# A four-layer graph network on one Trainium2 core: layer 0's node stage rewritten with preloaded operands, one block-diagonal product and grouped softmax

## The chip, the cores and the metric

The program runs on one core of one Trainium2 chip. The time is the device time of one execution in microseconds (us), as the median of several runs. Engine names are those of the profile: PE is the matrix engine (PEld its weight load), DVE the vector engine, ACT the scalar engine, POOL the gpsimd engine and SP the engine that issues most loads and stores. A name with a q behind it (SPq) is that engine's sequencer.

## The reference

Four graph layers run one after the other on 6,250 nodes of 64 values with 206,250 sorted edges; each adds its result to x and normalises the row. The change touches layer 0 alone, for which the reference is, cut to what matters:

```python
h_low  = relu(segment_sum(w_low[:, None]  * (x @ W_low)[src],  dst))
h_high = relu(segment_sum(w_high[:, None] * (x @ W_high)[src], dst))
h_mlp  = relu(x @ W_mlp)
feats  = concatenate([h_low @ av_low, h_high @ av_high, h_mlp @ av_mlp], axis=1)
att    = softmax(sigmoid(feats) @ att_vec / 3.0, axis=1)
out    = 3.0 * (att[:, 0:1] * h_low + att[:, 1:2] * h_high + att[:, 2:3] * h_mlp)
x      = layernorm(x + out)
```

The kernel sums weighted rows of x over the edges first and multiplies by the weights afterwards.

## The kernel before, in words

Nodes are padded to 49 tiles of 128, in seven blocks of seven tiles (`TB = 7`, `z.NB = 7`). `k.x` holds all nodes in SBUF for the whole program, loaded by `setup` (L127). `k.acc0` holds the weighted sums of layer 0, turned: partitions 0 to 63 carry the low branch, 64 to 127 the high one, and a column is a node.

Layer 0 has three stages. `placing` handles most edges in a grid and fills most of `k.acc0`. `layer0_rest`, the list stage, handles the edges that the grid did not hold: 51 bodies, in each of which SP loads 128 x 9 rows of edges (L717) and clears parts of two tables in DRAM for later layers (L719, L720), POOL issues nine gathers of x rows (L740), DVE scales them and builds one-hot matrices (L799 to L813), PE sums them by destination (L773) and DVE adds the sums into `k.acc0` (L825). POOL waits in each body for the rows, and in the middle of a body for PE (`through`). At the stage's end PE turns the degree row (L785).

`layer0_nodes`, the node stage, takes its turn after a barrier of all engines. SP loads seven constants (L899 to L904), then for each block a slice of x turned (`xt`, L907) and a slice of x (`xb`, L910), each into one buffer. For each block ACT copies a slice of `k.acc0` (L928); PE multiplies per tile three times, low, high and own (L954 to L956), into one PSUM tile of three banks; ACT rectifies it into `h` (L932). DVE multiplies by the attention vectors and reduces (L967, L969); ACT takes the sigmoid (L937); DVE computes three logits in seven small instructions (L974 to L983); ACT takes the exponential (L939); DVE makes the shares (L986 to L992), mixes the three branches and x (L994 to L1003) and normalises with `norm_vector` (L838 to L860), which waits for ACT's square root (L865) in the middle. DVE runs the blocks in a hardware loop, one block after the other; every buffer exists once. Layer 1 begins with another barrier.

The engines' programs are written out by hand in blocks of one function for each engine and meet in semaphores alone. A stage ends at a barrier of all engines, so nothing of the node stage runs beside the list stage.

Of the kernel before, what the change touches and what calls it, by code (L numbers as in the profile page):

```python
# [4 lines left out]
P = 128  # L5
# [6 lines left out]
D = 64  # L12
# [7 lines left out]
TB = 7  # L20
# [656 lines left out]

def layer0_rest(nc, z, k, a):
    NBK = z.NBK
    with ExitStack() as ctx:  # L680
# [28 lines left out]
        with nc.Block() as block:  # L709
            @block.sync  # L710
            def _(sp):
                sp.dma_start(deg[:, :], a["deg_w_d"].rearrange("(a n) -> a n", a=1)).then_inc(deg_in, 16)

# [154 lines left out]
def layer0_nodes(nc, z, k, a):  # L868

    with ExitStack() as ctx:  # L870
        sb, ps, sem = make(nc, ctx)
        w_low = sb("W_low", [P, D])
        w_high = sb("W_high", [P, D])
        w_mlp = sb("W_mlp", [D, D])
        av = sb("av", [P, 3 * D])
        att_vec = sb("att_vec", [P, 9])
        xb = sb("xb", [P, TB, D])
        xt = sb("xt", [D, TB * P])
        agg = sb("agg", [P, TB * P])
        h = sb("h", [P, TB, 3 * D])  # L880
        hp = sb("hp", [P, TB, 3 * D])
        f3 = sb("f3", [P, TB, 3])
        g3 = sb("g3", [P, TB, 3])
        l9 = sb("l9", [P, TB, 9])
        m1 = sb("m1", [P, TB])
        y = sb("y", [P, TB, D])
        s = sb("s", [P, 3 * TB])
        pb = ps("branches", [P, 3, 512])
        consts_in, x_in, staged, mm, relu, feats, sig, logit, expd, eps_in, eps_out, done = (
            sem(n) for n in ("consts_in", "x0_in", "staged", "branches_ready", "relu_ready", "feats_ready",  # L890
                             "sigmoid_ready", "logits_ready", "exp_ready", "var_ready", "std_ready", "x1_ready"))
        xt_in = sem("xt_in")
        blocks = sem("blocks_through")
        xv = a["x"].rearrange("(b t p) d -> b p t d", p=P, t=TB)
        with nc.Block() as block:

            @block.sync
            def _(sp):
                sp.dma_start(w_low[0:D, :], a["L0_gnn_W_low"]).then_inc(consts_in, 16)  # L899
                sp.dma_start(w_high[D:P, :], a["L0_gnn_W_high"]).then_inc(consts_in, 16)  # L900
                sp.dma_start(w_mlp[:, :], a["L0_gnn_W_mlp"]).then_inc(consts_in, 16)
                for n, w in enumerate((a["L0_gnn_av_low"], a["L0_gnn_av_high"], a["L0_gnn_av_mlp"])):
                    sp.dma_start(av[:, n * D:(n + 1) * D], w.rearrange("d a -> a d").to_broadcast([P, D])).then_inc(consts_in, 16)
                sp.dma_start(att_vec[:, :], a["L0_gnn_att_vec"].rearrange("(a i) j -> a (i j)", a=1).to_broadcast([P, 9])).then_inc(consts_in, 16)  # L904

                def load_turned(b):
                    sp.dma_start(xt[:, :], a["xT"][:, at(b, TB * P)]).then_inc(xt_in, 16)  # L907

                def load(b):
                    sp.dma_start(xb[:, :, :], xv[at(b)].rearrange("b p t d -> (b p) t d")).then_inc(x_in, 16)  # L910
                load_turned(0)
                load(0)
                with sp.Fori(0, z.NB - 1) as b:
                    sp.wait_ge(mm, b + 1)
                    sp.sem_inc(blocks, 1)
                    load_turned(b + 1)
                    sp.wait_ge(done, b + 1)
                    sp.sem_inc(blocks, 1)
                    load(b + 1)
                sp.wait_ge(blocks, 2 * (z.NB - 1))  # L920

            @block.scalar
            def _(act):
                sc = nc.scalar

                def stage(b):

                    sc.activation(agg[:, :], k.acc0[:, at(b, TB * P)], ACT.Copy).then_inc(staged, 1)  # L928

                def block_(b, more):  # L930
                    act.wait_ge(mm, b + 1)
                    sc.activation(h[:, :, :].rearrange("p t (j d) -> p j t d", d=D),  # L932
                                  pb[:, :, 0:TB * D].rearrange("p j (t d) -> p j t d", d=D), ACT.Relu).then_inc(relu, 1)
                    if more:
                        stage(b + 1)
                    act.wait_ge(feats, b + 1)
                    sc.activation(g3[:, :, :], f3[:, :, :], ACT.Sigmoid).then_inc(sig, 1)  # L937
                    act.wait_ge(logit, b + 1)
                    sc.activation(g3[:, :, :], f3[:, :, :], ACT.Exp, scale=1.0 / 3.0).then_inc(expd, 1)  # L939
                    norm_scalar(nc, act, s, b, eps_in, eps_out)  # L940
                stage(0)
                over_blocks(act, z.NB, block_)

            @block.tensor
            def _(pe):
                pe.wait_ge(consts_in, 16 * 7)
                with pe.Fori(0, z.NB) as b:
                    pe.wait_ge(staged, b + 1)
                    pe.wait_ge(xt_in, b * 16 + 16)
                    for t in range(TB):  # L950

                        col = slice(t * P, (t + 1) * P)
                        o = slice(t * D, (t + 1) * D)
# [4 lines left out]
                    pe.wait_ge(relu, b + 1)  # L958

            @block.vector  # L960
            def _(dve):
                v = nc.vector
                dve.wait_ge(consts_in, 16 * 7)
                with dve.Fori(0, z.NB) as b:

                    dve.wait_ge(relu, b + 1)
                    v.tensor_tensor(hp[:, :, :], h[:, :, :], av[:, :].unsqueeze(1).to_broadcast([P, TB, 3 * D]), ALU.mult)  # L967
                    dve.drain()
                    v.tensor_reduce(f3[:, :, :].rearrange("p t j -> p (t j)"),  # L969
                                    hp[:, :, :].rearrange("p t (j d) -> p (t j) d", d=D), AX, ALU.add).then_inc(feats, 1)  # L970

                    dve.wait_ge(sig, b + 1)
                    for i in range(3):
                        v.tensor_tensor(l9[:, :, i * 3:(i + 1) * 3], g3[:, :, i:i + 1].to_broadcast([P, TB, 3]),  # L974
                                        att_vec[:, i * 3:(i + 1) * 3].unsqueeze(1).to_broadcast([P, TB, 3]), ALU.mult)
                    dve.drain()
                    v.tensor_tensor(f3[:, :, :], l9[:, :, 0:3], l9[:, :, 3:6], ALU.add)
                    dve.drain()
                    v.tensor_tensor(f3[:, :, :], f3[:, :, :], l9[:, :, 6:9], ALU.add)
                    dve.drain()  # L980
                    v.tensor_reduce(m1[:, :], f3[:, :, :], AX, ALU.max)
                    dve.drain()
                    v.tensor_tensor(f3[:, :, :], f3[:, :, :], m1[:, :].unsqueeze(2).to_broadcast([P, TB, 3]),  # L983
                                    ALU.subtract).then_inc(logit, 1)
                    dve.wait_ge(expd, b + 1)
                    v.tensor_reduce(m1[:, :], g3[:, :, :], AX, ALU.add)  # L986
                    dve.drain()
                    v.reciprocal(m1[:, :], m1[:, :])
                    dve.drain()
                    v.tensor_scalar(m1[:, :], m1[:, :], 3.0, None, ALU.mult)  # L990
                    dve.drain()
                    v.tensor_tensor(g3[:, :, :], g3[:, :, :], m1[:, :].unsqueeze(2).to_broadcast([P, TB, 3]), ALU.mult)  # L992
                    dve.drain()
                    v.tensor_tensor(hp[:, :, :].rearrange("p t (j d) -> p (t j) d", d=D),  # L994
                                    h[:, :, :].rearrange("p t (j d) -> p (t j) d", d=D),
                                    g3[:, :, :].rearrange("p t j -> p (t j)").unsqueeze(2).to_broadcast([P, TB * 3, D]), ALU.mult)
                    dve.drain()
                    dve.wait_ge(x_in, b * 16 + 16)
                    v.tensor_tensor(y[:, :, :], xb[:, :, :], hp[:, :, 0:D], ALU.add)
                    dve.drain()  # L1000
                    v.tensor_tensor(y[:, :, :], y[:, :, :], hp[:, :, D:2 * D], ALU.add)
                    dve.drain()
                    v.tensor_tensor(y[:, :, :], y[:, :, :], hp[:, :, 2 * D:3 * D], ALU.add)  # L1003
                    norm_vector(nc, dve, k, y, s, b, eps_in, eps_out, done)
# [1799 lines left out]
```

## Time and profile before

| | us |
|---|---|
| median of 3 runs | 7302.02 (7299.49 to 7302.56) |
| the profiled execution's own time | 7307.13 |
| its span, first to last instruction | 7305.5 |
| list stage, from its first load to the last edge work | 2354 to 2961 |
| turning of the degree row | 2961 to 2983 |
| node stage of layer 0 | 2983 to 3109 |
| PE / DVE / POOL busy over the span | 68% / 72% / 60% |

The profile is one execution on the chip. Its span starts at the first instruction; 1.6 us of the execution's own time lie outside it. A timeline row has the start, the duration, the engine, the line, the operation, the operands, the count and in brackets the idle time of the engine before it with what ended that. A row of groups has the count, then busy time, the mean of one in ns, then idle time before it. A row of the view by windows has the stretch, its length, the busy time and count of PE, PEld, DVE, ACT and POOL, then the granted PE clock as a share of 2.4 GHz, the DMA share and GB/s.

### The profile page before, as it was taken

What the parts mean: (1) busy time and instruction counts of PE and PEld (TensorE: products, weight loads), DVE (VectorE), ACT (ScalarE), POOL (GpSimd) and SP (SyncE); (2) the same over time, 40 slices, a digit from 0 to 9 for tenths busy, and PEclk for the clock granted to TensorE, in tenths of its full rate; (3) what the DMA queues carried; (4) which work ended last, traced back from release to release, by engine and by line L of the source; (5) the groups of instructions that cost most, each with busy time, mean ns of one, the idle gap of its engine ahead of it and who ended that gap; (6) DMA issues with size and microseconds to landing.
All of it is one profiled execution on the core that took longest, in us unless ns stands there. A gap on an engine that the chain in (4) does not pass through costs nothing. (4 is left out here: it accounts for less than half of the span.)

```text
span 7305.5 us, 137290 instructions
## 1 busy us (share of the span) xinstructions
PE 4935.3 (68%) x48309; PEld 4218.9 (58%) x48310; DVE 5231.2 (72%) x9018; ACT 1639.5 (22%) x3235; POOL 4364.8 (60%) x4139
## 2 busy tenths in 40 slices
PE   2666666666654444447764399999957788787877
PEld 1444444444443333446653399999946666666665
DVE  5888888888886555546656666666657888888882
ACT  0222221222211111312223200000023444444443
POOL 3777777777775777037765255555306666666650
PEclk8777777777777666567776699999958988888995
DMA  3332233322332666121123111111114333333330
GB/s 112 114 118 104 104 109 105 121 104 104 108 105 63 143 141 139 21 64 29 29 59 102 21 26 26 25 27 26 19 29 134 106 106 110 101 106 110 109 84 9
DMA packets 385052, 597.54 MB, mean 82 GB/s; under 512 B 154735, under 2 KB 314531, under 8 KB 369635
## 3 DMA queue, kind: packets, MB, share of 16 engines
q1 hardware_dynamic: 241258, 470.49, 20.4%
q0 software_dynamic: 132896, 116.77, 7.5%
q8 instruction: 318, 5.21, 0.3%
q10 hardware_dynamic: 10454, 4.04, 0.2%
q14 instruction: 126, 1.03, 0.0%
HBM read 517.19 MB, written 211.55 MB: 100 GB/s over the span
## 5 line engine op out<-in xcount | busy, mean ns | idle before, releaser
L321 POOL DMA_INDIRECT pay_d<-row,place x1632 | 1710.3, 1048 | 598.0 <-issue 575.4
L419 PE MATMUL win<-onehot,val 128*128 128x128 f32 x4998 | 800.2, 323 | 388.3 <-DVEq L532 388.2
L419 PEld LDWEIGHTS win<-onehot,val 128*128 128x128 f32 x4998 | 723.0, 229 | 469.1 <-DVEq L532 414.9
L1823 POOL DMA_INDIRECT g_x<-xg_d,g_row x459 | 582.6, 1269 | 611.7 <-PE g_win L1843 409.4
L1843 PE MATMUL g_win<-g_hot,y_part 128*128 128x128 bf16 x14994 | 861.7, 220 | 120.5 <-DVE g_hot L1892 100.0
L1843 PEld LDWEIGHTS g_win<-g_hot,y_part 128*128 128x128 bf16 x14994 | 855.6, 99 | 124.7 <-DVE g_hot L1892 103.1
L2247 POOL DMA_INDIRECT m_from_src<-from_src_d,m_row x459 | 527.6, 1150 | 648.8 <-issue 373.3
L394 PE MATMUL pair<-hot_hi,hot_lo 128*128 128x392 bf16 (+3 forms) x1632 | 270.6, 325 | 522.3 <-DVE hot_hi L464 522.3
L2250 POOL DMA_INDIRECT m_from_dst<-from_dst_d,m_row x459 | 525.2, 1144 | 139.9 <-issue 136.8
L1167 POOL DMA_INDIRECT sorted_d<-s_row,s_place x459 | 444.6, 969 | 221.8 <-issue 127.7
L394 PEld LDWEIGHTS pair<-hot_hi,hot_lo 128*128 128x128 bf16 x1632 | 184.1, 120 | 644.8 <-DVE hot_hi L464 319.5
L740 POOL DMA_INDIRECT r_x<-in_x,r_row x459 | 436.9, 952 | 187.2 <-issue 136.0
L336 ACT ACTIVATE hot<-onehot 128x896 bf16<-128x896 f32 x357 | 333.9, 951 | 757.4 <-DVEq L532 757.4
L525 DVE TENSOR_TENSOR onehot<-near_dve,drel 128x896 f32<-128x896 f32 x357 | 389.2, 1090 | 159.5 <-PE deg L423 143.3
L2300 PE MATMUL m_win<-m_hot,m_parts 128*128 128x128 bf16 x2499 | 376.1, 244 | 131.6 <-DVE m_parts L2437 131.6
L773 PE MATMUL r_win<-r_onehot,r_val 128*128 128x160 f32 x918 | 228.4, 433 | 337.4 <-DVEq L801 337.4
L2297 PE MATMUL m_win<-m_hot,m_parts 128*128 128x128 bf16 x2499 | 384.9, 245 | 102.3 <-issue 102.3
L2279 PE MATMUL m_pre<-m_w_four,m_ea_t 96*128 96x192 f32 (+1 forms) x1428 | 449.4, 398 | 0.0
L773 PEld LDWEIGHTS r_win<-r_onehot,r_val 128*128 128x128 f32 x918 | 212.9, 296 | 363.4 <-DVEq L801 360.8
L1892 DVE TENSOR_TENSOR g_hot<-iota,g_drel 128x896 bf16<-128x896 f32 x364 | 374.4, 1086 | 62.9 <-PE g_win L1843 51.9
L2419 DVE TENSOR_TENSOR m_hot<-m_near_dve,m_drel 128x896 bf16<-128x896 f32 x361 | 390.5, 1082 | 14.4 <-PE m_win L2297 14.4
L2283 PEld LDWEIGHTS m_pre<-m_q_win,m_hot_t 128*128 128x128 bf16 x7497 | 334.6, 101 | 85.5 <-issue 14.1
(431 smaller groups left out, 11012.3 us busy)
## 6 DMA issues: line engine op xcount, KB each, us to landing
m_hot_t<-drow_d SPq DMA_DIRECT2D x52, 1568.0 KB
scan_d<-in_none SPq DMA_DIRECT2D x51, 1034.2 KB
lo_row<-lo_d SPq DMA_DIRECT2D x51, 1024.0 KB, 4.9
m_grid<-pay_d SPq DMA_DIRECT2D x52, 882.0 KB
pay_d<-in_fill SPq DMA_DIRECT2D x51, 882.0 KB
grid<-pay_d SPq DMA_DIRECT2D x51, 882.0 KB, 5.0
pay_d<-in_fill SPq DMA_DIRECT2D x51, 648.0 KB
row<-in_pay SPq DMA_DIRECT2D x51, 576.0 KB
```

What stands on the lines that cost most here:

```text
L321: pool.indirect_dma_start(a["pay_d"][:, :], bass.IndirectOffsetOnAxis(ap=place[j][:, c:c + 1], axis=0), row[j][:, c, :], None).then_inc(ro ...
L394: last = mm(pair[h][:, q, c * NT:BK * NT].rearrange("p (n s) -> p n s", s=NT), hot_lo[:, e, :], hot_hi[:, e, :].unsqueeze(1).to_broadcast( ...
L419: mm(win[:, :], val[u % 2][:, s, :], onehot[u % 2][:, s, :], start=(u == 0 and s == 0), stop=(u == NS - 1 and s == SUB - 1))
L740: pool.indirect_dma_start(xs[j][:, c, :], None, a["x"][:, :], bass.IndirectOffsetOnAxis(ap=row[j][:, c, AT_SRC:AT_SRC + 1].bitcast(i32), a ...
L773: mm(win[j][:, :], val[j][:, c, :], onehot[j][:, c, :], start=(c == 0), stop=(c == SC - 1))
L1167: pool.indirect_dma_start(a["sorted_d"][:, :], bass.IndirectOffsetOnAxis(ap=place[j][:, c:c + 1], axis=0), row[j][:, c, :], None).then_inc ...
L1823: pool.indirect_dma_start(xs[j][:, c, :], None, a["xg_d"][:, :], bass.IndirectOffsetOnAxis(ap=row[j][:, c, AT_SRC:AT_SRC + 1].bitcast(i32) ...
L1843: last = mm(win[:, h, 0:W], k.y[q][:, t, h * P:(h + 1) * P], hot[u][:, s, :], start=(t == 0 and q == 0), stop=(t == NT - 1 and q == 2))
L2247: pool.indirect_dma_start(ps_x[j][:, c, :], None, a["from_src_d"][:, :], bass.IndirectOffsetOnAxis(ap=row[j][:, c, AT_SRC:AT_SRC + 1].bitc ...
L2250: pool.indirect_dma_start(qs_x[j][:, c, :], None, a["from_dst_d"][:, :], bass.IndirectOffsetOnAxis(ap=row[j][:, c, AT_DST:AT_DST + 1].bitc ...
L2279: mm(out[:, first * D:(first + size) * D], ea_t[u % 2][0:size * F, o:o + P], w_four[0:size * F, 0:size * D], start=True, stop=False)
L2419: v.tensor_tensor(hot[u][:, :, :], numbers.unsqueeze(1).to_broadcast([P, SUB, W]), drel[j][:, u * SUB:(u + 1) * SUB].unsqueeze(2).to_broad ...
```

## The change

A new function `layer0` opens buffers that both stages of layer 0 share: the whole of x turned (`k.xt`, 64 x 6272), the weights and attention vectors. SP of the list stage loads them at its head, ahead of the first edge rows. The node stage loads nothing.

W_low and W_high become the two diagonal blocks of one 128 x 128 matrix `k.w_both`, whose other two blocks DVE clears at the head of the node stage. One product per tile of `k.acc0` itself with `k.w_both` gives both branches; ACT's copy of the slice is gone. PSUM holds two blocks at a time. `h` exists for all seven blocks. The softmax runs for blocks 0 to 2 and then 3 to 6 at once, the square root for blocks 0 to 4 and 5 to 6. x is read and written in `k.x` itself, the square moves from DVE to ACT, and subtracting the mean becomes one instruction with its scaling. All loops of the stage are written out; DVE and ACT take the blocks' parts in a fixed interleaved order. The core of the diff:

```diff
@@ layer0_rest, SP
                 sp.dma_start(deg[:, :], a["deg_w_d"].rearrange("(a n) -> a n", a=1)).then_inc(deg_in, 16)
+                sp.dma_start(k.w_both[0:D, 0:D], a["L0_gnn_W_low"]).then_inc(k.l0_in, 16)
+                sp.dma_start(k.w_both[D:P, D:P], a["L0_gnn_W_high"]).then_inc(k.l0_in, 16)
+                sp.dma_start(k.w_mlp[:, :], a["L0_gnn_W_mlp"]).then_inc(k.l0_in, 16)
...
+                sp.dma_start(k.xt[:, :], a["xT"]).then_inc(k.l0_in, 16)
@@ layer0_nodes, ACT
-                    sc.activation(agg[:, :], k.acc0[:, at(b, TB * P)], ACT.Copy).then_inc(staged, 1)
...
+                def rectify(b):
                     act.wait_ge(mm, b + 1)
+                    for half, (t0, t1_) in enumerate(halves):
+                        sc.activation(h[:, b * TB + t0:b * TB + t1_, 0:2 * D], both[b % 2 * 2 + half][:, 0:t1_ - t0, :], ACT.Relu).then_inc(relu, 1)
+                    sc.activation(h[:, tiles_of(b), 2 * D:3 * D], own[b % 2], ACT.Relu).then_inc(relu, 1)
...
+                def square(b):
+                    act.wait_ge(y_ready, b + 1)
+                    sc.activation(sq[b % 2][:, :, :], nodes_of(b), ACT.Square).then_inc(sq_ready, 1)
@@ layer0_nodes, PE
-                pe.wait_ge(consts_in, 16 * 7)
-                with pe.Fori(0, z.NB) as b:
-                    pe.wait_ge(staged, b + 1)
-                    pe.wait_ge(xt_in, b * 16 + 16)
+                pe.wait_ge(k.l0_in, 16 * 8)
+                pe.wait_ge(zeros_set, 2)
+                for b in range(NB):
+                    wait(pe, relu, 3 * (b - 1))
...
-                        nc.tensor.matmul(pb[:, 0, o], agg[0:D, col], w_low[0:D, :], start=True, stop=True)
-                        nc.tensor.matmul(pb[:, 1, o], agg[D:P, col], w_high[D:P, :], start=True, stop=True)
-                        last = nc.tensor.matmul(pb[:, 2, o], xt[:, col], w_mlp[:, :], start=True, stop=True)
+                        nc.tensor.matmul(both[b % 2 * 2 + i // 4][:, i % 4, :], k.acc0[:, col], k.w_both[:, :], start=True, stop=True)
+                        last = nc.tensor.matmul(own[b % 2][:, i, :], k.xt[:, col], k.w_mlp[:, :], start=True, stop=True)
@@ layer0_nodes, DVE
+                    dve.wait_ge(relu, 3 * b + 3)
+                    v.tensor_tensor(hp[:, :, :], h[:, tiles_of(b), :], k.av[:, :].unsqueeze(1).to_broadcast([P, TB, 3 * D]), ALU.mult)
...
+                    v.tensor_tensor(x, x, hp[:, :, 0:D], ALU.add)
+                    v.tensor_tensor(hp[:, :, D:2 * D], hp[:, :, D:2 * D], hp[:, :, 2 * D:3 * D], ALU.add)
+                    dve.drain()
+                    v.tensor_tensor(x, x, hp[:, :, D:2 * D], ALU.add)
+                    dve.drain()
+                    v.tensor_reduce(mean[:, :], x, AX, ALU.add)
+                    dve.drain()
+                    v.scalar_tensor_tensor(out=x, in0=mean[:, :].unsqueeze(2).to_broadcast([P, TB, D]), scalar=-1.0 / D, in1=x,
+                                           op0=ALU.mult, op1=ALU.add).then_inc(y_ready, 1)
...
+                    dve.wait_ge(sq_ready, b + 1)
+                    v.tensor_reduce(var[:, tiles_of(b)], sq[b % 2][:, :, :], AX, ALU.add)
```

DVE's parts have names: `weigh` is L967 and L969 as before, `logits` L974 to L983, `shares` L986 to L992, `mix` the product with the shares, the additions and the mean, `spread` the sum of squares, `scale` the last multiplication. Their order is: weigh 0, 1, 2; logits of the first group; weigh 3; shares of the first group; mix 0; weigh 4; mix 1; spread 0; weigh 5; mix 2; spread 1; weigh 6; spread 2; logits and shares of the second group; mix 3, 4; spread 3; mix 5; spread 4; variances of blocks 0 to 4; mix 6; spread 5; scale 0 to 4; spread 6; variances and scale of blocks 5 and 6.

SP at the head of the list stage, before (the first row waits for the barrier; `counts_i` is the number of rounds):

```order
67 L710 UNCONDITIONAL_BRANCH [waits barrier_Pool_Activation_PE_DVE_SP_release]
68 L712 DMA r_deg<-deg_w_d 1x6432
69 L663 TENSOR_LOAD counts_i
70 L663 ISA x2
74 L717 ISA [waits r0_free]
75 L717 DMA r_row<-pay_d 128x324
77 L719 DMA scan_d<-in_none 1344x197
```

And now, with the eight loads (`x_turned` is `k.xt`):

```order
68 L725 DMA r_deg<-deg_w_d 1x6432
69 L726 DMA w_both<-in_L_gnn_W_low 64x64
70 L727 DMA w_both<-in_L_gnn_W_high 64x64
71 L728 DMA W_mlp<-in_L_gnn_W_mlp 64x64
72 L730 DMA av<-in_L_gnn_av_low 128x64
73 L730 DMA av<-in_L_gnn_av_high 128x64
74 L730 DMA av<-in_L_gnn_av_mlp 128x64
75 L731 DMA att_vec<-in_L_gnn_att_vec 128x9
76 L732 DMA x_turned<-in_xT 64x6272
77 L663 TENSOR_LOAD counts_i
82 L737 ISA [waits r0_free]
83 L737 DMA r_row<-pay_d 128x324
```

The first load of edge rows, `r_row`, stood second on SP and now stands behind the eight loads, on the same queue.

ACT in the node stage, the body for one block as it was:

```order
233 L932 ACTIVATE h<-branches 128x3x7x64 [waits branches_ready]
234 L937 ACT_TABLE_LOAD
235 L937 ACTIVATE g<-f 128x21 [waits feats_ready]
236 L939 ACT_TABLE_LOAD
237 L939 ACTIVATE g<-f 128x21 [waits logits_ready]
238 L865 ACT_TABLE_LOAD
239 L865 ACTIVATE s<-s 128x7 [waits var_ready]
```

And the same engine in the second half of the stage now, from block 6's rectifying on:

```order
242 L927 ACTIVATE h<-both 128x4x128 [waits branches_ready]
243 L927 ACTIVATE h<-both 128x3x128
244 L928 ACTIVATE h<-own 128x7x64
245 L942 ACTIVATE sq<-x_nodes 128x448 [waits l0_y_ready]
246 L933 ACT_TABLE_LOAD
247 L933 ACTIVATE g<-f 128x84 [waits feats_ready]
248 L938 ACT_TABLE_LOAD
249 L938 ACTIVATE g<-f 128x84 [waits logits_ready]
250 L942 ACTIVATE sq<-x_nodes 128x448 [waits l0_y_ready] x3
251 L947 ACT_TABLE_LOAD
252 L947 ACTIVATE std<-var 128x35 [waits l0_var_ready]
```

A block had three table loads in its row; the whole stage now has five, and each rectifying is three instructions.

## Rows read from the trace of the kernel before

**Rows 1.** View by windows: the list stage, then the node stage.

```profile
2354.00:2961.00 607.00, 268.46 (x1071) 221.93 (x1071) 341.61 (x614) 71.54 (x51) 436.94 (x459) 0.68 0.68 134
...
2983.00:3109.00 126.00, 43.62 (x294) 42.30 (x294) 84.16 (x175) 54.18 (x62) 0.00 (x0) 0.50 0.11 27
```

**Rows 2.** View of waits, list stage, POOL: total us, times, longest us.

```profile
POOL r_x L740 <- issue: 136.0, 446, 0.4
...
POOL r_x L740 <- DMA r_row<-pay_d: 48.7, 5, 47.5
```

**Rows 3.** Timeline at the head of the list stage.

```profile
2353.57 0.26 SPq L712 DMA_DIRECT2D r_deg<-deg_w_d  x1
...
2355.41 0.39 SPq L717 DMA_DIRECT2D r_row<-pay_d  x1
...
2357.97 0.17 DVE L805 CAST r_dst_f<-r_row 128x9 f32<-128x9 int32 x1 [1.64 <-DMA r_row<-pay_d]
...
2358.61 1.00 POOL L740 DMA_INDIRECT r_x<-in_x,r_row  x1 [47.51 <-DMA r_row<-pay_d]
```

**Rows 4.** Timeline at the head of the node stage.

```profile
2983.01 0.54 SPq L899 DMA_DIRECT2D W_low<-in_L_gnn_W_low  x1
...
2986.92 0.47 SPq L907 DMA_DIRECT2D xt<-in_xT  x1
...
2990.91 0.47 PE L954 MATMUL branches<-W_low,agg 64*128 64x64 f32 x1 [8.46 <-DMA xt<-in_xT]
...
2997.18 1.29 ACT L932 ACTIVATE h<-branches 128x1344 f32<-128x1344 f32 x1 [11.88 <-PE branches L956]
...
2998.50 1.56 DVE L967 TENSOR_TENSOR hp<-h,av 128x1344 f32<-128x1344 f32 x1 [15.81 <-ACT h L932]
```

**Rows 5.** Timeline of DVE, last block of the node stage.

```profile
3102.78 0.62 DVE L1001 TENSOR_TENSOR y<-y,hp 128x448 f32<-128x448 f32 x1
3103.47 0.63 DVE L1003 TENSOR_TENSOR y<-y,hp 128x448 f32<-128x448 f32 x1
...
3108.03 0.62 DVE L859 TENSOR_TENSOR x_nodes<-y,s 128x448 f32 x1 [0.17 <-issue]
```

**Rows 6.** View of groups by form, node stage.

```profile
L967 DVE TENSOR_TENSOR hp<-h,av 128x1344 f32<-128x1344 f32 x7 | 10.9, 1558 | 24.6 <-ACT h L932 24.6
L969 DVE TENSOR_REDUCE f<-hp 128x21 f32<-128x1344 f32 x7 | 10.9, 1555 | 0.5
...
L845 DVE TENSOR_REDUCE s<-y 128x7 f32<-128x448 f32 x7 | 4.3, 620 | 0.5
...
L974 DVE TENSOR_TENSOR l<-g,att_vec 128x21 f32<-128x21 f32 x21 | 2.5, 177 | 2.0 <-ACT g L937 2.0
L939 ACT ACTIVATE g<-f 128x21 f32<-128x21 f32 x7 | 1.6, 223 | 1.1 <-DVE f L983 0.6
```

**Rows 7.** View by windows: layer 3's node stage, then two stretches of the grid stage.

```profile
7160.00:7180.00 20.00, 20.00 (x71) 13.87 (x70) 6.54 (x14) 6.00 (x9) 0.00 (x0) 0.50 0.00 0
2320.00:2324.00 4.00, 3.63 (x15) 3.15 (x16) 2.35 (x4) 1.90 (x2) 0.00 (x0) 0.50 0.01 2
2328.00:2332.00 4.00, 3.96 (x30) 2.85 (x28) 3.81 (x6) 0.96 (x2) 0.00 (x0) 1.00 0.00 0
```

**Rows 8.** Timeline of PE in the grid stage, first stretch of rows 7.

```profile
2320.37 3.33 PE L419 MATMUL win<-onehot,val 128*128 128x128 f32 x14 [24.69 <-DVEq L532]
```

**Rows 9.** View of DMA issues: KB of each, median us from issue to landing.

```profile
xg_d<-xg SPq DMA_DIRECT2D x1, 1666.0 KB, 12.0
xt<-in_xT SPq DMA_DIRECT2D x7, 224.0 KB, 3.2
...
x_nodes<-in_x SPq DMA_DIRECT2D x1, 0.2 KB, 39.9
```

**Rows 10.** Timeline of layer 3's first edge load and its first reader.

```profile
5488.08 0.37 SPq L2211 DMA_DIRECT2D m_hot_t<-drow_d  x1
...
5494.71 1.85 DVE L2461 TENSOR_SCALAR m_hot_t<-m_hot_t,iota_p 128x6272 bf16<-128x6272 bf16 x1 [9.93 <-DMA m_hot_t<-drow_d]
```

More of the change, by code:

```diff
@@ L675, in sec_view, with layer0 @@
     return a["pay_d"][z.grid_rows:z.grid_rows + z.sec_rows, :].rearrange("(n p c) w -> n p (c w)", p=P, c=SC)
+def layer0(nc, z, k, a):
+    with ExitStack() as ctx:
+        sb, ps, sem = make(nc, ctx)
+        k.xt = sb("x0_turned", [D, z.NP])
+        k.w_both = sb("w_both", [P, P])
+        k.w_mlp = sb("W_mlp", [D, D])
+        k.av = sb("av", [P, 3 * D])
+        k.att_vec = sb("att_vec", [P, 9])
+        k.l0_in = sem("l0_consts_in")
+        layer0_rest(nc, z, k, a)
+        layer0_nodes(nc, z, k, a)
 def layer0_rest(nc, z, k, a):
@@ new lines, in layer0_nodes @@
+        h = sb("h", [P, NT, 3 * D])
+        hp = sb("hp", [P, TB, 3 * D])
+        f3 = sb("f3", [P, NT, 3])
+        g3 = sb("g3", [P, NT, 3])
+        l9 = sb("l9", [P, NT, 9])
+        m1 = sb("m1", [P, NT])
+        sq = [sb(f"sq0{b}", [P, TB, D]) for b in range(2)]
+        mean = sb("mean0", [P, TB])
+        var = sb("var0", [P, NT])
+        std = sb("std0", [P, NT])
+        both = [ps(f"both{b}", [P, 4, P]) for b in range(4)]
+        own = [ps(f"own{b}", [P, 512])[:, 0:TB * D].rearrange("p (t d) -> p t d", d=D) for b in range(2)]
@@ new lines, in _ @@
+                rectify(0)
+                rectify(1)
+                rectify(2)
+                squash(0)
+                rectify(3)
+                raise_(0)
+                rectify(4)
+                square(0)
+                rectify(5)
+                square(1)
+                rectify(6)
+                square(2)
+                squash(1)
+                raise_(1)
+                square(3)
+                square(4)
+                square(5)
+                root(0)
+                square(6)
@@ L962, in _ @@
                 v = nc.vector
[L963 to L967, printed above, removed]
-                    dve.drain()
[L969 to L975, printed above, removed]
-                    dve.drain()
-                    v.tensor_tensor(f3[:, :, :], l9[:, :, 0:3], l9[:, :, 3:6], ALU.add)
+                v.memset(k.w_both[0:D, D:P], 0.0).then_inc(zeros_set, 1)
@@ L978, in _, with logits @@
+                def logits(i):
+                    lo, hi = groups[i][0] * TB, groups[i][1] * TB
+                    count, tiles = hi - lo, slice(lo, hi)
+                    dve.wait_ge(sig, i + 1)
+                    for n in range(3):
+                        v.tensor_tensor(l9[:, tiles, n * 3:(n + 1) * 3], g3[:, tiles, n:n + 1].to_broadcast([P, count, 3]),
+                                        k.att_vec[:, n * 3:(n + 1) * 3].unsqueeze(1).to_broadcast([P, count, 3]), ALU.mult)
                     dve.drain()
-                    v.tensor_tensor(f3[:, :, :], f3[:, :, :], l9[:, :, 6:9], ALU.add)
+                    v.tensor_tensor(f3[:, tiles, :], l9[:, tiles, 0:3], l9[:, tiles, 3:6], ALU.add)
@@ new lines, in _ @@
+                weigh(0)
+                weigh(1)
+                weigh(2)
+                logits(0)
+                weigh(3)
+                shares(0)
+                mix(0)
+                weigh(4)
+                mix(1)
+                spread(0)
+                weigh(5)
+                mix(2)
+                spread(1)
+                weigh(6)
+                spread(2)
+                logits(1)
+                shares(1)
+                mix(3)
+                mix(4)
+                spread(3)
@@ L1007, in layer1 @@
+                mix(5)
+                spread(4)
+                variances(0)
+                mix(6)
+                spread(5)
+                scale(0)
+                spread(6)
+                variances(1)
+                scale(1)
+                dve.drain()
 def layer1(nc, z, k, a):
```

140 lines of the change are left out of this document (64 added, 76 removed).

## The prediction

> **What bounds the kernel now.** I read the view by windows first, to find the two stages that the change touches [rows 1]: the list stage takes 607 us and the node stage 126 us, under 2% of the execution. Only these can move. Then I read who holds each stage.
>
> In the list stage POOL is busy for 436.94 us [rows 1] and idle for another 136.0 us between its own gathers, in 446 pieces of 0.4 us at most that end on nothing but issue [rows 2]. Together that is 573 of the 607 us: POOL issues 459 gathers without a break, some 1.25 us apart. It waits for edge rows 48.7 us, of which 47.5 are the one wait before its first gather [rows 2]. So the stage is as long as POOL's chain of gathers, and whatever delays the first gather delays the end by as much. The first gather starts 0.64 us after the first reader of `r_row` (2358.61 against 2357.97), 3.2 us after SP issued that load at 2355.41 [rows 3].
>
> In the node stage DVE is busy 84.16 of 126 us and POOL does nothing [rows 1]. At its head everybody waits: the loads begin at 2983.01, PE starts at 2990.91 when `xt` has landed, ACT rectifies at 2997.18, DVE starts at 2998.50 [rows 4]. From there to DVE's last end, 3108.03 + 0.62 = 3108.65 [rows 5], DVE runs seven blocks in 110.15 us, 15.7 a block, of which 12.0 (84.16 / 7) are work. Waiting for ACT's `h` takes 24.6 us in all, 15.8 of them at the head [rows 4, 6]; the rest is mostly gaps of 0.07 us between an instruction and the one that needs its result (3102.78 + 0.62 against 3103.47 [rows 5]) and three short meetings with ACT in a block. DVE sets the end of this stage.
>
> **The change part by part: DVE's work.** Weighing a block stays 1.558 + 1.555 and two gaps, 3.27 us [rows 6]; seven make 22.9. Mixing: one product of the same 1344 elements (1.56), two additions that don't depend on each other, a third, a reduction of 0.62 and the combined subtraction, which no row shows. I take it as one addition, 0.63: the least would be 0.62 as a reduction, the most the two instructions that it replaces, 0.17 more, which over seven blocks is 1.2 us. With four gaps that is 1.56 + 4 x 0.63 + 0.62 + 0.3 = 5.0, seven times 34.9 [rows 5, 6]. The reduction of the squares, 0.70 with its gap: 4.9. The last scaling, 0.55 to 0.63: 4.0. The logits are seven small instructions and the shares four, which took 0.18 at 21 elements [rows 6]; at 63 and 84 I take 0.25 each with the gap, so 22 of them 5.5, where before it was 77. Variances and reciprocals: 4 x 0.25 = 1. The sum is 73.2 us of DVE in a row.
>
> Meetings with ACT: a sigmoid cost 2.0 / 7 = 0.29 us of waiting [rows 6]. Two of these, one exponential (the other has a block's weighing over it) and one square root come to about 1.5. The table loads stand ahead of the waits in ACT's order and DVE's weighing covers them; rectifying no longer needs one.
>
> **PE and the head.** With all operands in place PE starts after the barrier and two tiny clears by DVE, at about 2983.3 instead of 2990.91. A block took 2997.18 - 2990.91 = 6.27 us [rows 4]. Per tile PE ran low and high side by side and own behind them; now it runs the block-diagonal product and own one behind the other, also two. The new shape, 128 x 128 with 128 columns in float32, took 3.33 / 14 = 0.24 us a pass at 1.2 GHz [rows 8], so with two passes each a tile costs 0.85 to 0.9 us and a block 6.0 to 6.3: no gain in PE's rate. Its first block ends at 2989.6. Rectifying in three parts costs 1.29 and two more starts of about 0.2 (0.223 for 21 elements [rows 6]), 1.7. DVE starts at 2991.3, 7.2 us earlier.
>
> DVE weighs the first three blocks before anything else, 3.27 each, while PE delivers one in 6.0: it waits 2.7 twice, and about 0.8 more for block 3 behind the sigmoid, 6.3 in all. From then on PE is ahead. The end is 2991.3 + 73.2 + 1.5 + 6.3 = 3072.3 instead of 3108.65: **36.3 us less**.
>
> **The list stage pays.** SP now issues eight loads between `r_deg` and `r_row`. The same eight took from 2983.01 to 2986.92 + 0.47 = 2987.39, 4.4 us [rows 4]. SP issues nothing else then, and POOL, DVE and PE all wait for `r_row` there; no work covers it. If the transfers ran side by side, the delay would be these 4.4 us, the lower end. But the last of the eight, x turned, is 64 x 6272 x 4 bytes = 1568 KB. The nearest row is a load of 1568 KB that was read 6.63 us after its issue [rows 10]. Issued at 2353.9 + 3.9 = 2357.8, it lands at 2364.4. `r_row` stands behind it on the same queue. A load behind others does land later: the first `xt`, behind seven small loads, came 4.0 us after its issue, where the median is 3.2 [rows 4, 9]. I add 0.6 for its 162 KB and 0.64 for POOL: first gather at 2365.7, **7.0 us later**. The upper end is the store of 1666 KB that took 12.0 us [rows 9]: 2369.8 plus the same 1.2 is 12.4 us later. I take 7.0, the row with the same bytes in the same direction.
>
> The Trainium skill, "DMA: Bandwidth & Descriptors", section on queues, rings and completion order, says that each DMA engine consumes the descriptors of one ring in order. No run here shows yet whether `r_row` waits for all of x turned; by the page the delay would be the 7.0, without it the 4.4.
>
> Everything that was hidden in the node stage goes: seven loads of `xt` and of `xb` lay behind DVE's chain, except the first (in the 7.2 us), and ACT's copies beside PE. They give nothing more.
>
> **Sum.** -36.3 + 7.0 = -29.3. The profiled execution took 7307.13 us of its own time (span 7305.5), so 7277.8 for that one; its own time is 5.1 above the median. From the median 7302.0 that is **7273**.
>
> **Rivals.** First, PE's clock rises to 2.4 GHz. It was at 0.50, 1.2 GHz, in the whole node stage [rows 1]. For a rise: in the grid stage, with the same full 128 x 128 shape, the clock was 0.50 in one stretch and 1.00 eight microseconds later, PE having been busy for most of it [rows 7]. Against: layer 3's node stage had PE busy for 20.00 of 20 us with products of 65 rows and the clock stayed at 0.50 [rows 7]; half of the new products still use 64 rows. With the rise a block costs 3.1 us from the second on, DVE hardly waits (-6.3) and starts up to 1 us earlier: 7266. The Trainium skill, "TensorE: Matmul & The Clock Gate", Part 1, has sustained activity release the throttle; by it this rival would be the rule, and the row of layer 3 does not agree with it.
>
> Second, the blocks don't overlap as drawn. ACT keeps one order: rectifying of blocks 5 and 6 stands behind squares of blocks 0 and 1. If DVE finds `h` late for every block by ACT's 1.7 us, or has as much from the squares, it pays 7 x 1.7 = 12: 7285. Against: squares are wanted a whole weighing later than they can start.
>
> Third, slower: x turned lands as slowly as the load of all of x at the program's start, 39.9 us after its issue [rows 9]; the KB in that row are those of one piece, the load is 1568 KB. Then `r_row` and POOL start at 2357.8 + 39.9 + 1.2 = 2398.9, 40.3 late, and the end is 40.3 - 36.3 = 4 us later than before: 7306. The turning point is a landing 36 us after issue. Against: that load moved pieces of 256 bytes beside three other large loads, x turned has rows of 25 KB and an idle machine.
>
> **Chances and range.** Forecast 0.50, clock 0.33, no overlap 0.11, slow load 0.04, something else 0.02. The bounds of the load (4.4 to 12.4) put the forecast between 7270 and 7278, the clock's case between 7263 and 7271. I take 7260 to 7284: both cases with 3 us for what is rounded, and most of the third. A measurement of this kernel can tell 0.2%, 14.6 us, from no change; that is 7287.4. Faster by more: 0.91 (the first two, most of the third); within: 0.07; slower by more: 0.02.
>
> **What would show it.** In the changed profile: PE of the node stage starts under 1 us after the barrier; DVE's `hp` starts 8 us after it; the stage lasts some 90 us instead of 126; DVE waits for `h` about 14 us in all, 8 at the head and twice 2.7 behind it; granted clock 0.50. In the list stage POOL's first gather comes 12.1 us after the issue of `r_deg` (2358.61 - 2353.57 = 5.0 before, and 7.0), and its later waits stay as they are. The forecast is wrong if POOL's gathers get gaps, if the first gather moves by over 13 us, or if DVE's busy time in the node stage isn't near 70 us.

## The result, and the profile after

| | us |
|---|---|
| change, median of 20 runs | 7289.53 (7279.53 to 7298.10) |
| before, median of 20 runs beside them | 7304.98 (7297.67 to 7309.76) |
| ratio | 0.9978, 95% interval 0.9971 to 0.9985 |
| the changed kernel's profiled span | 7286.1 (before 7305.5) |

The change makes the kernel 15.4 us faster, 0.2%. The direction is the forecast's; the size is about half of the 29.3 us forecast, and 7289.5 lies above the range, 7260 to 7284. The kernel before was 3.0 us slower in these runs than in those that the forecast started from (7304.98 against 7302.02); the change lies above the range also when this is taken off. Both stages deviate. I measure both from the issue of `r_deg`, the first instruction of the list stage on SP, because its place in the span moves by several us between executions of the same code: 2353.57 before, 2349.32 in the change, 2347 to 2358 in the experiments.

| from the traces, us | before | forecast | change |
|---|---|---|---|
| `r_deg` to POOL's first gather | 5.04 | 12.1 | 16.73 |
| `r_deg` to the node stage's start | 629.44 | 636.4 | 640.70 |
| node stage, to the next stage's first product | 126.19 | 89.9 | 102.07 |
| both together | 755.63 | 726.3 | 742.77 |

So -29.3 became -12.9: the node stage gave back 12.2 us of its 36.3, and the list stage cost 11.3 instead of 7.0. The rest of the median's 15.4, some 2.5 us, is no more than the runs scatter.

**The node stage.** The view by windows of the changed kernel, the whole stage and then three parts of it, answers to [rows 1]:

```profile
2989.50:3092.00 102.50, 65.71 (x196) 48.91 (x196) 67.32 (x99) 21.63 (x39) 0.00 (x0) 0.50 0.00 0
2990.00:3000.00 10.00, 9.54 (x29) 7.18 (x30) 0.22 (x2) 0.08 (x1) 0.00 (x0) 0.50 0.01 2
3000.00:3020.00 20.00, 20.00 (x61) 14.87 (x61) 6.23 (x4) 4.07 (x9) 0.00 (x0) 0.50 0.00 0
3020.00:3057.00 37.00, 36.17 (x108) 26.86 (x108) 29.57 (x39) 9.26 (x18) 0.00 (x0) 0.50 0.00 1
```

DVE's work fell to 67.32 us. PE, though, issues a third fewer passes than before (196 against 294) and is busy for longer (65.71 against 43.62). It hardly rests until its last product at 3056, and between 3000 and 3020 DVE has work for 6.23 us only. The timeline of ACT and DVE in the same stage shows a block every 9.38 us (2999.92, 3009.30), where [rows 4] had 6.27:

```profile
2999.92 0.98 ACT L927 ACTIVATE h<-both 128x512 f32<-128x512 f32 x2 [39.88 <-PE own L979]
...
3001.45 1.56 DVE L992 TENSOR_TENSOR hp<-h,av 128x1344 f32<-128x1344 f32 x1 [11.13 <-ACT h L928]
...
3009.30 0.98 ACT L927 ACTIVATE h<-both 128x512 f32<-128x512 f32 x2 [7.96 <-PE own L979]
...
3010.75 1.56 DVE L992 TENSOR_TENSOR hp<-h,av 128x1344 f32<-128x1344 f32 x1 [6.11 <-ACT h L928]
```

The view of groups by form adds DVE's waits up: 29.0 us for `h`, where the forecast had 14.3. It also names an oddity on PE's weight loads: those of the own product stand 11.0 us idle behind nothing but issue.

```profile
L979 PEld LDWEIGHTS own<-W_mlp,x_turned 64*128 64x128 f32 x98 | 24.5, 310 | 11.0 <-issue 11.0
L992 DVE TENSOR_TENSOR hp<-h,av 128x1344 f32<-128x1344 f32 x7 | 10.9, 1559 | 29.1 <-ACT h L928 29.0
...
L1045 DVE SCALAR_TENSOR_TENSOR x_nodes<-mean,x_nodes 128x448 f32<-128x448 f32 x7 | 4.4, 625 | 0.5
```

In the timeline of PE a tile's two products, each of two passes, start 0.70 and 0.62 us after the one before, 1.34 for a tile (2990.46, 2991.16, 2991.78, 2992.50):

```profile
2990.46 0.77 PE L978 MATMUL both<-w_both,acc 128*128 128x128 f32 x2 [1.10 <-DVE w_both L986]
2991.16 0.69 PE L979 MATMUL own<-W_mlp,x_turned 64*128 64x64 f32 x2
2991.78 0.79 PE L978 MATMUL both<-w_both,acc 128*128 128x128 f32 x2
2992.50 0.69 PE L979 MATMUL own<-W_mlp,x_turned 64*128 64x64 f32 x2
```

**The list stage.** Its head in the timeline answers to [rows 3]:

```profile
2349.32 0.26 SPq L725 DMA_DIRECT2D r_deg<-deg_w_d  x1
...
2353.56 0.47 SPq L732 DMA_DIRECT2D x_turned<-in_xT  x1
2355.82 0.36 SPq L737 DMA_DIRECT2D r_row<-pay_d  x1
...
2365.18 0.17 DVE L825 CAST r_dst_f<-r_row 128x9 f32<-128x9 int32 x1 [13.47 <-DMA r_row<-pay_d]
...
2366.05 1.00 POOL L760 DMA_INDIRECT r_x<-in_x,r_row  x1 [58.55 <-DMA r_row<-pay_d]
```

`r_row` is issued 4.66 us later than before, counted from `r_deg` (6.50 against 1.84), as forecast, but its reader starts 9.36 us after the issue instead of 2.56. The view of DMA issues gives x turned 11.4 us to landing, so it lands at 2364.96, and the rows are read 0.22 us behind that:

```profile
x_turned<-in_xT SPq DMA_DIRECT2D x1, 1568.0 KB, 11.4
```

From there POOL's chain runs as it did; the view of waits has the same short gaps as [rows 2] and one longer first wait:

```profile
POOL r_x L760 <- issue: 137.4, 451, 0.3
POOL r_x L760 <- DMA r_row<-pay_d: 59.5, 4, 58.6
```

### The profile page after: what moved, and what is told of

The parts are those of the page before. It is cut to its first block and busy times, and to the rows that moved or that the text cites. A ratio compares the mean times of both kernels' runs of the same rounds, so it can differ in the third digit from the quotient of the medians.

```text
span 7286.1 us, 136760 instructions
## 1 busy us (share of the span) xinstructions
PE 4954.8 (68%) x48211; PEld 4220.9 (58%) x48212; DVE 5215.9 (72%) x8941; ACT 1607.8 (22%) x3212; POOL 4366.9 (60%) x4139
```

## The experiments

Two questions stood open: why a tile costs PE 1.34 us and not 0.85, and what `r_row` waits for. For the first there were three theories: (A) each switch between a product over 128 rows and one over 64 costs time; (B) the block-diagonal product is slow by itself; (C) the change of PSUM bank between the products costs it. The first four runs share 10 runs of before (median 7302.95), the last four 12 (7303.5), and each ratio is against these. The change itself was not run again beside them and the medians scatter by several us, so a difference from the change is read from the lengths of the stages in the traces.

### Own products behind the block-diagonal ones

```diff
                         nc.tensor.matmul(both[b % 2 * 2 + i // 4][:, i % 4, :], k.acc0[:, col], k.w_both[:, :], start=True, stop=True)
+                    for i in range(TB):
+                        t = b * TB + i
+                        col = slice(t * P, (t + 1) * P)
                         last = nc.tensor.matmul(own[b % 2][:, i, :], k.xt[:, col], k.w_mlp[:, :], start=True, stop=True)
```

> Edit: in each block PE runs the seven block-diagonal products first, then the seven own products, instead of one after the other tile by tile. All else is the change. In the change a block takes PE 9.38 us, 1.34 per tile (0.72 for the block-diagonal product, 0.62 for own) at 1.2 GHz. Theory A, PE loses the overlap of a weight load with the product before it at every switch between products of 128 rows and of 64 rows: only two switches are left in a block, a block takes 6.0 to 6.7 us, the node stage 87 to 90 us instead of 102, the time falls by 12 to 15 us against the change. Theory B, the 128 x 128 block-diagonal product is slow by itself, 0.72 us: a block takes 7 x 0.72 + 7 x 0.43 = 8.0 us or more, the node stage 95 us or more. Theory C, any change of the PSUM bank from product to product costs: as A, but then the next run stays slow.

Measured: 7268.8 us, ratio 0.9952 (0.9935 to 0.9968); node stage 82.8. The timeline of PE now has two switches in a block instead of fourteen:

```profile
2994.39 3.33 PE L978 MATMUL both<-w_both,acc 128*128 128x128 f32 x14 [1.10 <-DVE w_both L989]
2997.65 3.25 PE L982 MATMUL own<-W_mlp,x_turned 64*128 64x64 f32 x14
3000.82 3.29 PE L978 MATMUL both<-w_both,acc 128*128 128x128 f32 x14
3004.05 1.77 PE L982 MATMUL own<-W_mlp,x_turned 64*128 64x64 f32 x14
```

The first block took 3000.82 - 2994.39 = 6.43 us for the same 28 passes that took 9.38. Neither product is slow by itself, at 128 rows or at 64: B falls. The twelve switches that went are worth 2.95 / 12 = 0.246 us each. From the fourth row on the passes take half: the clock rose, as the view by windows shows. That is why the stage is shorter than the 87 to 90 us expected; no theory had the rise.

```profile
2993.00:3001.00 8.00, 6.90 (x31) 6.50 (x31) 0.43 (x3) 0.07 (x1) 0.00 (x0) 0.50 0.01 2
3001.00:3009.00 8.00, 8.00 (x55) 7.65 (x56) 4.74 (x4) 2.76 (x6) 0.00 (x0) 0.82 0.00 0
3009.00:3017.00 8.00, 8.00 (x66) 7.55 (x66) 7.03 (x11) 5.69 (x10) 0.00 (x0) 1.00 0.01 2
```

### Own product over 128 rows

The order stays, tile by tile; x turned and W_mlp get 64 more rows of zeros, so that all products have 128 rows.

```diff
-        k.xt = sb("x0_turned", [D, z.NP])
+        k.xt = sb("x0_turned", [P, z.NP])
-        k.w_mlp = sb("W_mlp", [D, D])
+        k.w_mlp = sb("W_mlp", [P, D])
...
+                v.memset(k.xt[D:P, :], 0.0)
+                v.memset(k.w_mlp[D:P, :], 0.0)
```

> Edit: the own product gets 128 rows too: x turned and its weights lie in tiles of 128 partitions whose lower 64 are cleared by DVE at the head of the list stage, where it waits. The order tile by tile stays. Theory A (switches between 64 and 128 rows cost): all products are of one kind, a pass takes about 0.24 us, a tile 0.95, a block 6.0 to 6.7 us, the node stage 88 to 91 us. Theory B (the block-diagonal product is slow by itself) and theory C (change of the PSUM bank): a block stays at 9.4 us or gets slower, the node stage stays at 102 us.

Measured: 7276.32 us, ratio 0.9959 (0.9945 to 0.9973); node stage 81.1. In the timeline of PE a tile costs 0.86 us (3004.04 to 3004.90) at the same clock:

```profile
3003.16 0.77 PE L980 MATMUL both<-w_both,acc 128*128 128x128 f32 x2 [1.10 <-DVE w_both L988]
3003.72 0.53 PE L981 MATMUL own<-W_mlp,x_turned 128*128 128x64 f32 x2
3004.04 0.74 PE L980 MATMUL both<-w_both,acc 128*128 128x128 f32 x2
3004.58 0.53 PE L981 MATMUL own<-W_mlp,x_turned 128*128 128x64 f32 x2
3004.90 0.74 PE L980 MATMUL both<-w_both,acc 128*128 128x128 f32 x2
...
3010.22 0.44 PE L980 MATMUL both<-w_both,acc 128*128 128x128 f32 x2
```

Bank and order are those of the change, so C falls too. What differs is the number of rows alone: seven tiles of 0.855 are 5.98 us, and (9.38 - 5.98) / 14 = 0.243 us a switch agrees with the 0.246 above. It is a mean of two directions: from the block-diagonal product to own 0.72 us in the change against 0.54 here, back 0.62 against 0.32. The clock rose here too, at the start of the second block (the last row), so the stage undercuts the 88 to 91 us expected. The weight loads show where the time goes. Their timeline first for the change, then for this kernel:

```profile
2990.43 0.50 PEld L978 LDWEIGHTS both<-w_both,acc 128*128 128x128 f32 x2 [1.15 <-issue]
2991.16 0.50 PEld L979 LDWEIGHTS own<-W_mlp,x_turned 64*128 64x128 f32 x2 [0.23 <-issue]
2991.78 0.50 PEld L978 LDWEIGHTS both<-w_both,acc 128*128 128x128 f32 x2
```

```profile
3003.51 0.55 PEld L981 LDWEIGHTS own<-W_mlp,x_turned 128*128 128x128 f32 x2
3003.94 0.55 PEld L980 LDWEIGHTS both<-w_both,acc 128*128 128x128 f32 x2
3004.37 0.55 PEld L981 LDWEIGHTS own<-W_mlp,x_turned 128*128 128x128 f32 x2
```

Here the load for the own product starts 0.21 us ahead of that product (3003.51 against 3003.72), beside the passes before it; in the change both start at 2991.16. So at a switch of rows the load starts only with its product, and its time lies bare; what holds it back the rows do not show. The Trainium skill, "TensorE: Matmul & The Clock Gate", Part 2, the step on weight loads, has them pulled ahead of running products when the row groups don't conflict or when they go to the background buffer. By the second of these alone a switch would cost nothing; the trace agrees among products of one kind and disagrees at a switch.

### Three products of 64 rows, as before

```diff
-                        nc.tensor.matmul(both[b % 2 * 2 + i // 4][:, i % 4, :], k.acc0[:, col], k.w_both[:, :], start=True, stop=True)
+                        nc.tensor.matmul(both[b % 2 * 2][:, i, :], k.acc0[0:D, col], k.w_both[0:D, 0:D], start=True, stop=True)
+                        nc.tensor.matmul(both[b % 2 * 2 + 1][:, i, :], k.acc0[D:P, col], k.w_both[D:P, D:P], start=True, stop=True)
```

> Edit: the block-diagonal product is undone: low and high are again two products of 64 rows each, straight from the sums of the list stage, each branch in a PSUM bank of its own, with the preloaded weights; ACT rectifies the three banks in three instructions. Everything else of the change stays (preloading, grouped softmax, interleaved blocks). Theory A and theory B: a block takes what it took before the change, 6.0 to 6.3 us, and the node stage falls from 102 to 87 or 88 us, the time by 14 us against the change. Theory C (change of bank): a block stays near 9 us.

Measured: 7271.65 us, ratio 0.9958 (0.9942 to 0.9975); node stage 86.9. ACT's timeline has a block every 5.97 us:

```profile
2995.87 0.98 ACT L927 ACTIVATE h<-both 128x448 f32<-128x448 f32 x2 [37.06 <-PE own L980]
...
3001.84 0.98 ACT L927 ACTIVATE h<-both 128x448 f32<-128x448 f32 x2 [4.56 <-PE own L980]
```

ACT rectifies the two branches in two instructions of 448 elements here. The rest of the change with the old products is 15.1 us better in this stage than the change: the block-diagonal product, mixed with the own one, is the loss. No clock helped here: it stayed at 0.50, in this window with PE fully busy, and DVE waits 14.2 us for `h`, the forecast's own figure.

```profile
3000.00:3020.00 20.00, 20.00 (x144) 20.00 (x142) 12.51 (x19) 7.56 (x14) 0.00 (x0) 0.50 0.00 1
```

### The eight loads at the end of the list stage, in two places

First behind SP's last edge rows and clears:

```diff
                 over_rounds(sp, z, k, body)
                 sp.dma_start(a["drel_d"][NR * NBK].rearrange("p s -> (p s)"), a["far"][0, 0:P * z.NT]).then_inc(cleared, 16)
+                sp.dma_start(k.w_both[0:D, 0:D], a["L0_gnn_W_low"]).then_inc(k.l0_in, 16)
...
+                sp.dma_start(k.xt[:, :], a["xT"]).then_inc(k.l0_in, 16)
```

> Edit: the eight loads of layer 0's node stage move on SP from the head of the list stage to its end, behind the last rows and clears (about 2912 us of 2961). In the change POOL's first gather comes 16.7 us after the issue of the degree row, where it was 5.0 before. Theory A, the loads delay the stage only because the first edge rows are issued behind them and land behind x turned: the first gather comes 5.0 us after the degree row again, POOL's chain has no new gaps, the list stage is 11 to 12 us shorter than in the change and the whole time 11 to 12 us less. Theory B, the stage pays for the 1.6 MB wherever they stand, because the last gathers then land later: the gain at the head is given back at the end, the time stays within 4 us of the change.

Measured: 7281.87 us, ratio 0.9972 (0.9960 to 0.9985). The first gather is back at 5.1 us after `r_deg`, but the node stage starts 633.5 after it, 4.1 later than before. That lies between the two expectations. SP runs ahead of the others, so the load was issued while POOL's last gathers were still running. It took 18.0 us, and the timeline has DVE waiting for gathered rows right behind it:

```profile
2911.98 0.47 SPq L743 DMA_DIRECT2D x_turned<-in_xT  x1
...
2932.24 0.75 DVE L831 TENSOR_TENSOR r_val<-r_x,r_near_dve 128x576 f32<-128x576 f32 x1 [10.60 <-DMA r_x<-in_x,r_row]
...
2945.75 0.76 DVE L831 TENSOR_TENSOR r_val<-r_x,r_near_dve 128x576 f32<-128x576 f32 x1 [4.42 <-DMA r_x<-in_x,r_row]
```

The same two waits in the kernel before:

```profile
2933.50 0.75 DVE L811 TENSOR_TENSOR r_val<-r_x,r_near_dve 128x576 f32<-128x576 f32 x1 [7.73 <-DMA r_x<-in_x,r_row]
...
2947.96 0.75 DVE L811 TENSOR_TENSOR r_val<-r_x,r_near_dve 128x576 f32<-128x576 f32 x1 [5.36 <-DMA r_x<-in_x,r_row]
```

Only the first of them grew, by 2.9 us, not both as the next expectation says. From `r_deg` DVE passes it 4.9 us later than before (584.8 against 579.9), and the stage ends 4.1 later.

Then the loads stand one step later, behind the store of `deg_d`, where the gathers are over and PE turns the degree row for 21 us:

```diff
                 sp.dma_start(a["deg_d"].rearrange("(a n) -> a n", a=1), deg[:, 0:z.NP]).then_inc(deg_out, 16)
+                sp.dma_start(k.w_both[0:D, 0:D], a["L0_gnn_W_low"]).then_inc(k.l0_in, 16)
...
+                sp.dma_start(k.xt[:, :], a["xT"]).then_inc(k.l0_in, 16)
                 sp.wait_ge(deg_out, 16)
```

> Edit: the eight loads move on SP behind the store of the degrees at the end of the list stage, where PE turns the degree row for 21 us and the trace shows no other transfer. With the loads behind the last rows, the first gather came 5.1 us after the degree row, but two late waits of DVE for gathered rows grew and the stage won only 7.2 of 11.6 us. Theory A, that loss is contention of x turned with the last gathers: here nothing is in flight, the loads take 3.9 + 11.4 us, land before the turning ends, the list stage with the turning lasts 629 to 630 us from the degree row's load, as before the change, and the time is 11 to 12 us under the change. Theory B, the loss comes from the loads' late landing itself: the node stage starts late, PE waits for x turned, and the gain stays at 7 us or less.

Measured: 7274.85 us, ratio 0.9956 (0.9942 to 0.9969). The node stage starts 631.0 us after `r_deg`, within 1.6 of before: the load is hidden (issued at 2962.06, landed 11.6 later, with PE turning until 2978.88), and 9.7 of the 11.3 us are back. The median lies 14.7 us under the change's, more than the 11 to 12 expected, and more than this trace accounts for.

```profile
2957.82 21.06 PE L805 MATMUL r_deg_t<-ones,r_deg 1*128 1x1 f32 x98 [4.41 <-DVEq L852]
...
2962.06 0.47 SPq L748 DMA_DIRECT2D x_turned<-in_xT  x1
```

### x turned on ACT's queue

```diff
-                sp.dma_start(k.xt[:, :], a["xT"]).then_inc(k.l0_in, 16)
...
             def _(act):
+                act.dma_start(k.xt[:, :], a["xT"]).then_inc(k.l0_in, 16)
```

> Edit: x turned is issued from ACT's queue at the head of the list stage, at the same time; the seven small loads stay ahead of the rows on SP. In the change the first gather comes 16.7 us after the degree row instead of 5.0; the row load is issued 4.7 us later and takes 9.4 us to land instead of 2.6. Theory A, the rows wait in their own queue until x turned is through: now they pass, land 2.6 to 4 us after issue, and the first gather comes 9 to 11 us after the degree row. Theory B, the transfers are slow because all engines are shared: the row load still takes 7 us or more and the first gather comes at 14 us or later. What the gathers behind it lose to x turned is open; at most 5 us.

Measured: 7281.95 us, ratio 0.9972 (0.9961 to 0.9983); first gather 13.3 us after `r_deg`. The timeline:

```profile
2349.39 0.55 ACTq L767 DMA_DIRECT2D x_turned<-in_xT  x1
...
2355.58 0.69 SPq L736 DMA_DIRECT2D r_row<-pay_d  x1
...
2361.84 0.17 DVE L825 CAST r_dst_f<-r_row 128x9 f32<-128x9 int32 x1 [9.35 <-DMA r_row<-pay_d]
```

x turned took 10.3 us and landed at 2359.69, 4.1 after `r_row`'s issue. The rows were read 6.26 us after their issue: not the 2.56 of a free machine, not the 9.36 of the change. They were still late on a queue that holds no large load, so the order of one queue is not the whole cause. The result lies between the two expectations and does not tell how much of the rest is the shared transfer and how much SP's own seven small loads. The Trainium skill, "DMA: Bandwidth & Descriptors", section on queues, rings and completion order, has SP's and ACT's queues served by the same 16 DMA engines; by that, a large load on ACT's queue can delay rows on SP's. This row fits, though seven small loads stand ahead of it too. In [rows 4, 9] a load behind seven such small ones came 0.8 us later than its median; if that holds here, which is an estimate, most of the 3.70 us belong to x turned.

### The same bytes into 128 partitions

At the head x turned's bytes go into a tile of 128 partitions that nothing reads, and the real load stands behind the store of `deg_d`.

```diff
-                sp.dma_start(k.xt[:, :], a["xT"]).then_inc(k.l0_in, 16)
+                sp.dma_start(wide[:, :], a["xT"].rearrange("d (h n) -> (d h) n", h=2)).then_inc(wide_in, 16)
```

> Edit, for the price of the load alone: at its place at the head of the list stage the same 1568 KB are loaded into a tile of 128 partitions that nobody reads, in 128 rows of 12.5 KB; x turned itself is loaded behind the store of the degrees. In the change the load into 64 partitions landed 11.4 us after its issue, where layer 3's load of 1568 KB into 128 partitions was read after 6.6 us. Theory A, the number of partitions (rows) sets the rate: it lands in 6 to 7.5 us and the first gather comes 12 to 13 us after the degree row instead of 16.7. Theory B, the source in DRAM or the seven small loads ahead set it: 10 us or more, first gather unchanged.

Measured (one run, 7299.45 us; its time says little, as it loads x turned twice):

```profile
r_wide<-in_xT SPq DMA_DIRECT2D x1, 1568.0 KB, 8.3
x_turned<-in_xT SPq DMA_DIRECT2D x1, 1568.0 KB, 10.5
```

128 partitions, with rows half as long, take 8.3 us where 64 take 10.5 here at another place. At the same place 64 took 11.4 in the change and 12.3 to 12.6 in the three kernels that left the load there. So the shape, partitions and row length together, makes 3.1 of the 4.8 us between 11.4 and the 6.6 that I took from [rows 10], judged by single loads; what makes the rest was not settled. 8.3 lies between the two expectations, and so does the first gather, 14.1 us after `r_deg`.

### Both mends together

The own product over 128 rows, and the loads behind the store of `deg_d`.

> Edit: the two mends together, own product of 128 rows and the eight loads behind the store of the degrees. If both causes are named rightly they add: node stage 81 to 83 us instead of 102, list stage 629 to 630 us from the degree row's load instead of 641, so 31 to 33 us under the change and 43 to 46 under the kernel before, 7257 to 7262 us. If one of them only shifted a wait, the sum is smaller by 5 us or more.

Measured: **7258.92 us** (7246.46 to 7262.34, 5 runs), ratio 0.9931 (0.9918 to 0.9945): 44.6 below before, where the change won 15.4, with intervals far apart. From `r_deg` to the node stage 630.3, node stage 79.9, together 710.2: 32.5 less than the change. In its windows, list stage and node stage:

```profile
2353.29:2983.63 630.34, 291.24 (x1169) 245.12 (x1169) 348.91 (x617) 71.54 (x51) 437.43 (x459) 0.66 0.66 132
2983.63:3063.54 79.91, 23.99 (x196) 23.77 (x197) 66.85 (x98) 21.40 (x39) 0.01 (x1) 0.65 0.00 1
```

DVE works 66.85 of 79.91 us and waits for `h` once, 6.7 us at the head: it is the bound again, as the prediction drew it.

## Why the prediction was right in direction and wrong in size

**PE's rate, the step that failed.** The prediction has "a tile costs 0.85 to 0.9 us and a block 6.0 to 6.3: no gain in PE's rate". The sum does not follow from its row: four passes of 0.24 [rows 8] are 0.95 us a tile and 6.7 a block. The range written came near all the same, for without switches a block took 5.98 with all products over 128 rows and 6.43 sorted. What failed is that [rows 8] hold fourteen equal passes in a row, and the change alternates two kinds: nothing was put for a switch. Fourteen switches of 0.243 us make a block 9.38. With that DVE's first `h` comes 11.4 us after the stage's start instead of 8.0, and its waits are 29.0 instead of 14.3. PE, forecast to be ahead from block 4 on, held DVE up at six of the seven blocks.

**DVE's work** was right. The row of 73.2 us and 1.5 of meetings, 74.7, came to 72.4: from 3001.45 to the last end at 3091.72 are 90.27, less the 17.9 of later waits for `h`. That is 2.3 better than forecast; with waits 14.7 worse, it gives the 12.2 us by which the stage missed within 0.2. The subtraction with scaling in one instruction, which no row of before showed, took 0.625; I had put 0.63.

**The list stage, the second miss, in one term.** The issue of eight loads was put at 4.4 and took 4.66. x turned was put at 6.6 us, from [rows 10], "the row with the same bytes in the same direction", and took 11.4. The same bytes were not the same load: that row's tile has 128 partitions, x turned 64. `r_row` did come right behind it, and the delay of 11.3 us in the stage lies inside the bounds of 4.4 and 12.4, near the end that I did not take. This term and the switches in the node stage make up the miss of 16.4 us in the two stages.

**The rivals.** The clock at 2.4 GHz did not come in the change, as forecast, but the ground given does not carry it. Layer 3's row [rows 7] was set against a rise because half of the new products still use 64 rows; sorted by kind, half of them still do, and the clock rose. It rose too with all products over 128 rows and with both mends (0.65 over the stage), and stayed at 0.50 with three products of 64 rows, which have no switch between 64 and 128 either. That the forecast had the clock right was luck. The blocks that don't overlap came in size, near 7285, but not by their mechanism: DVE's waits fall as PE's block time has it, and where PE is fast the order on ACT costs nothing (one wait for `h` in the last kernel). x turned at 39.9 us did not come; four loads of 816 KB stood beside the one taken for this, not three.

**What was named as a sign** and held: PE starts 0.44 us after DVE's first clear, granted clock 0.50, DVE's busy time near 70, no new gaps in POOL's chain. What showed the forecast wrong was the stage's length, and the first gather's place, 16.7 us after `r_deg`. None of the three signs that would have called the forecast wrong came: no gaps, the first gather 11.7 us later and not 13, DVE busy for 67.3 us. The length of PE's block, on which it failed, was not among them.

## What to carry to other kernels

A row of many equal products prices only a row of equal products. Where the new order mixes products over 128 and over 64 rows, put all of one kind first or fill the smaller operand with zeros: here twice the rows cost nothing and each avoided switch gave back 0.24 us. Filling x turned took DVE 5.29 us of clearing at the head of the list stage, which did not make that stage longer (630.3 us with both mends, 631.0 with the loads alone moved). A load that must be ready for the next stage belongs where no engine waits for any transfer; moving eight loads by one stage end gave 9.7 us, and moving them beside the last gathers 7.2.

## What the runs showed of the hardware that was not expected

**PE was busy throughout, and the clock at either level.** In the change PE was busy for 20.00 of 20 us at 0.50, and the clock was at 0.50 over the whole stage; three 64-row products had 20.00 of 20 at 0.50 as well. With the same products sorted by kind PE was busy for 8.00 of 8 us, and the clock rose from 0.50, 1.2 GHz, to 1.00, 2.4 GHz, during the second block; so it did with all products over 128 rows. The Trainium skill, "TensorE: Matmul & The Clock Gate", Part 1, releases the throttle on sustained activity; the change's node stage does not agree with it, the sorted kernel does. What makes the difference was not tried.

**A large load was felt on other queues.** With x turned on ACT's queue, and seven small loads ahead on its own, `r_row` was read 6.26 us after its issue instead of 2.56. Beside x turned at the end of the stage, DVE's longest wait for POOL's gathers was 10.6 us, where the kernel before has 7.7 there.
